# A gated cross-attention and quantised feed-forward block on one core: first chain over three engines, DMA transposes in the ramp, filler products on TensorE, one weight difference moved

## The chip, the cores and the metric

The kernel runs on one core of a Trainium2 chip. The metric is the device time of one execution in microseconds (us). Three runs of the kernel before gave 1214.18, 1214.28 and 1213.83 us; their median is 1214.18 us. TensorE is called PE in the profile, VectorE DVE, ScalarE ACT, GpSimd POOL and SyncE SP. SP issues all the transfers (SPq in the rows).

## What is computed

`x` and `ctx` are 8 x 512 x 1024 in float32. The first part adds a gated linear recurrence over time, the second a gated feed-forward layer whose activations and weights are rounded to integers of -127 to 127:

```python
x = x + tanh(g_xattn[0]) * wkv(time_decay, time_first, layernorm(x), ctx)
x = x + tanh(g_ffn[0]) * ffn(layernorm(x), w1, b1, w2, b2)

def ffn(h, w1, b1, w2, b2):
    h = dyn_quant_linear(h, w1, b1)      # one scale for all of h, one per row of w1
    h = gelu(h)
    return dyn_quant_linear(h, w2, b2)   # the same again
```

`wkv` is a recurrence in which `exp(k)` and `exp(k) * v` decay by a factor per channel and are summed over time; the output is the quotient of the two sums.

## The kernel before

The program has five instruction streams written by hand, one for each engine, which meet in semaphores. Each engine runs its stream in order. There is no scheduler: the order of the work is the order of the calls in `block.sync`, `block.gpsimd`, `block.scalar`, `block.vector` and `block.tensor`.

**Stage one, the recurrence** (about 25 to 329 us of the profile). Eight batches b, each of NT = 4 tiles of 128 time steps by 1024 channels, and for each batch NC = 8 steps s of 128 channels. PE transposes `exp(k) * v` and `exp(k)` (`kv_transpose`), DVE scans along time (`scan`, L901, L906), ACT forms the reciprocal (L712, L713), POOL multiplies (`divide`, L561), PE transposes back and adds x (`y_product`), ACT copies out (`y_out`, L696).

**The head** (0 to 25 us) is what has to happen before the first scan. The four tiles of x of batch 0 are loaded one by one (`load_x0`, L297), then ctx and batch 1. DVE takes mean and variance of all four tiles (`x_bn`, L924, and `x_moments`, L938). ACT takes `Ln` and `Exp` of the variance (`x_rsqrt`, L678 and L679), POOL refines the reciprocal root by a Newton step and forms the scale and offset of the exponent (`x_coefs`, L541 to L547), ACT computes dec, eu and lsc (L748 to L751) and then `exp_k` (L687), POOL multiplies tiles 0 and 1 of V by it (`ekv`, L556) and DVE tiles 2 and 3 (L994). DVE forms the scaled identity TGI (L999). PE waits for TGI and for all products and then makes the first eight transposes (`kv_transpose(0, 0, 0)`, L1331), of which the first scan has to wait for the last. The later batches take tiles 2 and 3 of the next batch's mean and variance on ACT (`x_sums`, L662, and `x_squares`, L670).

**The join** (329 to 348 us). DVE has the mean of the last batch's result (`x2_mean`), ACT squares it (L770), DVE takes largest values (L1010), POOL reduces over partitions (L590), and after two Newton steps on DVE `q_coef` is raised: the scale `qs` and offset `qo` of each tile are known. `evict_w1a(0..3)` (L956) copies the first four transposed pieces of w1 out of PSUM; two of them stand between the steps of that chain, two among the first roundings.

**The ramp** (348 to 418 us). NTB = 8 turns tb. Each multiplies G0 = 4 pieces of w1 by the 512 columns of turn tb: `ramp_product`, L1397, eight matmuls of 512 columns for each piece. Each turn needs the quantised x of its four tiles t, transposed. For each tile: ACT normalises in float32 (`normalise(k)`, L784), DVE adds and subtracts MAGIC and writes bf16 (`round_x`, L1039), PE transposes in eight steps (`xq_transpose`, L1331), DVE evicts (`evict_x`, L1043). ACT applies gelu to each product (`ramp_gelu`, L790), DVE takes the maximum (`ramp_max`, L1048), SP stores the result (`store_ramp`, L339). ACT normalises eight tiles ahead (AHEAD = 2 * NT) before its loop over turns, then one for each gelu. In PE's turn the four transposes of the next turn stand behind its products 0, 0, 1 and 2. The last two turns' DVE stream takes in `prep_w1` (L1054), on which the first transposes of the next stage's weights by DMA depend (`transpose_w1`, L348).

**Stage two** (418 to 807 us) is the rest of the first layer, `group_product` (L1423), with gelu, stores, and w2 prepared and transposed by DMA in its shadow. Towards its end DVE forms sixteen differences of quarters of w2 (`w2_form(t, c)`, L1152), since **stage three** (from 814 us) multiplies by a seven-product scheme: a block B of 256 rows takes products c11 (A11 B11 and A12 B21, L1467), HS1 TF1, HS2 TF2, S3 TF3, HS4 B22 and A22 TF4 (L1454).

**The border** (807 to 833 us) lies between the two. DVE takes the last two maxima (L1168), the overall maximum (L1186), POOL reduces it (L633), and ACT and DVE scale and round block 0 (`scale_h`, L845; `round_h`, L1200; DVE's share of the scaling is L1289), then DVE forms HS1, HS2, S3 and HS4 (`first_forms`, L1295 to L1306). SROW (L1311) follows, then DVE's rounds of block 1. SP loads part 4 of block 1 into a buffer that part 0 leaves, so only after DVE's round of part 0 of block 1, and so on for parts 5 to 7 (`load_h`, L410). ACT's stream for block 0 is: `seed` (L852), scale parts 0 to 3 of block 1, `copy_e5` (L857), scale parts 4 and 5, `copy_u2` (L862), scale parts 6 and 7. PE's product S3 TF3 of block 0 waits for `copy_u2`:

```python
                    pe.wait_ge(u2_ok, B + 1)
                    if first:
                        pe.wait_ge(hs_ready, 6)
                    product(2, s3, TF3, True)
```

Of the kernel before, what the change touches and what calls it, by code (L numbers as in the profile page):

```python
# [59 lines left out]
def flamingo_wkv_ffn(nc, x, ctx, g_xattn, g_ffn, time_decay, time_first, w1, b1, w2, b2, out):  # L60
# [30 lines left out]
    with ExitStack() as es:  # L91
# [74 lines left out]

        w1T0 = words(E_W, 2048).bitcast(BF16).rearrange("p (g c i) -> p g c i", g=G0, c=NC)
# [39 lines left out]
        def y_at(t, p):  # L207
# [20 lines left out]
        xn_ready, qb_ready, xq_T, xq_ready = (sem(n) for n in ("xn_ready", "qb_ready", "xq_T", "xq_ready"))  # L228
        mm1, gelu, h_max = sem("mm1"), sem("gelu"), sem("h_max")
# [25 lines left out]
        EKV_DVE = (2, 3)  # L255
# [4 lines left out]
        AHEAD = 2 * NT  # L260
# [7 lines left out]
                      (0, 2), (1, 2), (2, 2), (3, 2), (0, 3), (1, 3), (2, 3), (3, 3))  # L268
        G_ALL = RAMP_GELU + NG * (NI - G0) + 1
# [12 lines left out]
        with nc.Block() as block:  # L282
# [3 lines left out]
            def _(sp):  # L286
# [77 lines left out]

                for tb in range(NTB - 2):
                    store_ramp(tb, tb % 4)
                    if tb == 4:
                        for m in (4, 5):
                            sp.dma_start(W1F[m % 2], w1[m * P:(m + 1) * P, :]).then_inc(w1_ld[m % 2], 16)
# [8 lines left out]
                sp.wait_ge(h_max, G0 * (NTB - 1))  # L378
                load_w2(0)
# [131 lines left out]
            def _(pool):  # L511
# [19 lines left out]
                def x_coefs(b, par):  # L531
# [6 lines left out]
                    if not isinstance(b, int) or b > 0:  # L538
                        by_act = slice(NT * par + ACT_TILES[0], NT * par + NT)
                        nc.gpsimd.tensor_scalar(bnm[:, by_act, 0], m32[:, by_act], ROOT, 0.0, ALU.mult, ALU.add)  # L540
# [37 lines left out]
                x_coefs(0, 0)  # L578
                ekv(0, 1, 0, 0, (0, 1))
# [28 lines left out]
                pool.wait_ge(qb_ready, 6 * NT)  # L608
# [39 lines left out]
            def _(act):  # L648
# [8 lines left out]
                def x_sums(b, gen, par, tiles):  # L657
                    act.wait_ge(x_ld[par], 16 * gen)
# [14 lines left out]
                def x_rsqrt(b, par):  # L673
                    c = slice(NT * par, NT * par + NT)
                    if not isinstance(b, int) or b > 0:
                        stat.sync()
# [68 lines left out]
                act.wait_ge(memset_ok, 1)  # L745
                x_rsqrt(0, 0)
                act.wait_ge(const_dve, 1)
# [4 lines left out]
                exp_k(0, 0, 0, range(NT))  # L752
# [27 lines left out]
                nc.scalar.activation(y0, y0, ACT.Exp, scale=-0.5).then_inc(ylog_ready, 1)  # L780

# [14 lines left out]
                for k in range(AHEAD):  # L796
                    normalise(k)
                act.wait_ge(q_coef, 2)
                with act.Fori(0, NTB - 2) as tb:
                    for i in range(G0):  # L800
                        ramp_gelu(tb, i)
                        normalise(NT * tb + i + AHEAD)
                for tb in (NTB - 2, NTB - 1):
                    for i in range(G0):
                        ramp_gelu(tb, i)
                        if NT * tb + i + AHEAD < NTT:
                            normalise(NT * tb + i + AHEAD)

# [81 lines left out]
            def _(dve):  # L890
# [91 lines left out]
                for t in range(NT):  # L982
                    last_bn = x_bn(0, None, 0, t)
                x_moments(last_bn, 0, range(NT))
# [12 lines left out]
                dve.wait_ge(tanh_ok, 1)  # L997
                dve.wait_ge(ident_ok, 1)
                nc.vector.tensor_scalar(TGI, identf[:, :], tg[:, 0:1], None, ALU.mult).then_inc(tgi_ok, 1)  # L999
# [20 lines left out]
                evict_w1a(0)  # L1020
                dve.wait_ge(amr_ready, 1)
                nc.vector.tensor_scalar(ams, ams, (QMAX * QEPS) ** 2, None, ALU.max).then_inc(amr_ready, 1)
                dve.wait_ge(r2_ready, 1)
                newton(rs2[:, :], tq2[:, :], qs[:, :])
# [5 lines left out]
                own(nc.vector.tensor_tensor(y2c, y0, ams, ALU.mult))  # L1030
                own(nc.vector.tensor_scalar(sx, y2c, 1.0 / QMAX, None, ALU.mult))
                nc.vector.tensor_scalar(sc1[:, 0:G0], sw1[:, 0:G0], sx, None, ALU.mult).then_inc(q_coef, 1)
                evict_w1a(1)

                def round_x(k, t):
                    dve.wait_ge(xn_ready, k + 1)
                    ge(dve, xq_T, k - 1)
                    tb_x = arena[:, bass.ds(A_W + k * D, D)]
                    nc.vector.tensor_scalar(qb[:, t % 2, :], tb_x, MAGIC, -MAGIC, ALU.add, ALU.add).then_inc(qb_ready, 1)  # L1039

                def evict_x(tb, t):
                    dve.wait_ge(xq_T, NT * tb + t + 1)
# [16 lines left out]
                def ramp(tb, more):  # L1059


                    k = NT * (tb + 1)
                    evict_x(tb + 1, 0)
                    round_x(k + 2, 2)
                    evict_x(tb + 1, 1)
                    round_x(k + 3, 3)
                    ramp_max(tb, 0)
                    evict_x(tb + 1, 2)
                    if more:
                        round_x(k + 4, 0)  # L1070
                    else:
                        prep_w1(0, 0, 0, 1)
                    ramp_max(tb, 1)
                    evict_x(tb + 1, 3)
                    if more:
                        round_x(k + 5, 1)
                    else:
                        prep_w1(1, 1, 1, 1)
                    ramp_max(tb, 2)
                    ramp_max(tb, 3)  # L1080

                round_x(0, 0)
                round_x(1, 1)
                evict_w1a(2)
                evict_x(0, 0)
                round_x(2, 2)
                evict_x(0, 1)
                round_x(3, 3)
                evict_x(0, 2)
                round_x(4, 0)  # L1090
# [445 lines left out]
```

## Time and profile before

| | |
|---|---|
| median of 3 runs | 1214.18 us (1213.83 to 1214.28) |
| the profiled execution, its own time | 1213.08 us |
| its span, first to last instruction | 1211.0 us |
| mean granted clock of PE | 0.954 of full speed |
| PE busy | 1077.0 us (89% of the span), 5425 matmuls |
| DVE / ACT / POOL busy | 933.9 / 639.1 / 399.0 us |
| chain that ended last | PE 68%, DVE 14%, issue 9%, ACT 5%, POOL 2%, DMA 1% |

The profiled execution took 1213.08 us, of which 1211.0 us are the span and 2.1 us lie around it; it is 1.1 us shorter than the median of the runs. The chain that ended last is the work that, followed back from the last instruction, set the end. The clock is told as a share of 2.4 GHz: 1.00 is 2.4 GHz and 0.50 is 1.2 GHz. Times within the span start at its first instruction.

### The profile page before, as it was taken

How to read it: one execution, taken by the hardware profiler on the slowest of the kernel's cores; microseconds unless marked ns; L12 is line 12 of the kernel's file. 1: busy time of each engine (PE TensorE's matmuls, PEld its weight loads, DVE VectorE, ACT ScalarE, POOL GpSimd, SP SyncE). 2: the span in 40 equal slices, each digit the busy share in tenths (PEclk: the TensorE clock that was granted, in tenths of full speed). 3: DMA queues.
4: the chain of work that ended last, by engine and by line, in shares of the span. 5: the costliest groups of instructions: out<-in, count | busy, mean ns of one | idle time of the engine just before them, and what ended most of it. 6: DMA issues, size and time to landing. Idle time of an engine off the chain costs nothing.

```text
span 1211.0 us, 18316 instructions
## 1 busy us (share of the span) xinstructions
PE 1077.0 (89%) x5425; PEld 588.8 (49%) x5425; DVE 933.9 (77%) x1193; ACT 639.1 (53%) x952; POOL 399.0 (33%) x360
## 2 busy tenths in 40 slices
PE   1778767776669999999999999979999999999998
PEld 1667656665535544444444444433444444444443
DVE  5999999999778766655556464798788878887883
ACT  3788888886679533333333333344554355445530
POOL 2565565555400133323242223511131113112211
PEclk9888898888779999999999999989999999999999
DMA  7244445333113699997978889986777677767752
GB/s 278 90 147 182 178 169 208 130 147 139 43 57 110 205 301 306 304 307 242 293 221 276 261 274 280 291 288 215 279 271 247 248 278 266 249 248 281 260 191 104
DMA packets 183425, 268.36 MB, mean 222 GB/s; under 512 B 70320, under 2 KB 135904, under 8 KB 181600
## 3 DMA queue, kind: packets, MB, share of 16 engines
q1 hardware_dynamic: 183392, 267.97, 65.9%
q8 instruction: 15, 0.25, 0.1%
q14 instruction: 18, 0.15, 0.0%
HBM read 151.54 MB, written 100.66 MB: 208 GB/s over the span
## 4 chain that ended last, share of the span: by engine, by line
PE 68%; DVE 14%; issue 9%; ACT 5%; POOL 2%; DMA 1%; DVEq 0%; ACTq 0%; SPq 0%; POOLq 0%
PE psum L1423 30%; PE psum L1454 27%; DVE arena L901 5%; PE psum L1397 4%; PE psum L1467 4%; DVE arena L906 3%; PE psum L1331 2%; DVE bns L924 1%; ACT arena L705 1%; ACT arena L712 1%; PE psum L1354 1%; ACT arena L696 1%; DVE mx L960 1%; ACT arena L687 1%; POOL arena L561 1%
## 5 line engine op out<-in xcount | busy, mean ns | idle before, releaser
L1423 PE MATMUL psum<-arena 128*128 128x512 bf16 x1776 | 383.6, 379 | 0.0
L1454 PE MATMUL psum<-arena 128*128 128x512 f16 x1520 | 330.9, 379 | 1.8 <-ACT arena L862 1.8
L1423 PEld LDWEIGHTS psum<-arena 128*128 128x128 bf16 x1776 | 173.8, 98 | 209.3
L824 ACT ACTIVATE arena<-psum,cols,sc 128x1024 f32<-128x1024 f32 x111 | 133.6, 1204 | 251.4 <-PE psum L1423 238.4
L1454 PEld LDWEIGHTS psum<-arena 128*128 128x128 f16 x1520 | 148.7, 98 | 181.4 <-ACT arena L862 2.3
L1117 DVE TENSOR_REDUCE hmax<-arena 128x1024 f32 (+1 forms) x111 | 134.3, 1218 | 127.3 <-ACT arena L824 126.7
L845 ACT ACTIVATE arena<-arena,one 128x1024 f32<-128x1024 f32 x125 | 152.4, 1238 | 78.8 <-DMA arena<-h_spill 74.6
L639 POOL TENSOR_TENSOR arena<-arena 128x1024 f32<-128x1024 f32 x32 | 83.3, 2610 | 298.9 <-DMA arena<-x_spill 277.8
L901 DVE TENSOR_TENSOR_SCAN arena<-dec,psum 128x511 f32<-128x511 f32 x128 | 148.3, 1200 | 0.3 <-issue 0.3
L1200 DVE TENSOR_SCALAR arena<-arena 128x1024 f16<-128x1024 f32 x128 | 113.0, 888 | 42.2 <-ACT arena L845 42.1
L1331 PE MATMUL psum<-identf,arena 128*128 128x128 f32 x513 | 81.8, 311 | 62.4 <-DVE arena L906 30.5
L561 POOL TENSOR_TENSOR arena<-arena 128x512 f32<-128x512 f32 x64 | 81.3, 1270 | 118.9 <-ACT arena L713 118.2
L1358 PE MATMUL psum<-arena 128*128 128x128 f32 x512 | 75.9, 294 | 43.7 <-POOL arena L561 43.3
L523 POOL TENSOR_SCALAR arena<-arena,iw 128x1024 f32<-128x1024 f32 x32 | 35.8, 1118 | 228.8 <-DVE sc L1057 228.8
L1331 PEld LDWEIGHTS psum<-identf,arena 128*128 128x128 f32 x513 | 66.8, 160 | 70.3 <-DVE arena L906 42.7
L1358 PEld LDWEIGHTS psum<-arena 128*128 128x128 f32 x512 | 69.2, 204 | 56.0 <-POOL arena L561 53.9
L906 DVE SCALAR_TENSOR_TENSOR arena<-psum,eu,arena 128x1024 f32<-128x1024 f32 x64 | 82.2, 1284 | 3.4 <-PE psum L1358 0.7
L556 POOL TENSOR_TENSOR arena<-arena 128x512 f32<-128x512 f32 x62 | 78.1, 1281 | 1.4 <-ACT arena L687 1.4
L1354 PE MATMUL psum<-arena,identf 128*128 (+1 forms) x256 | 78.0, 459 | 0.0
L712 ACT ACTIVATE arena<-arena,lsc 128x512 f32<-128x512 f32 x64 | 46.3, 723 | 58.7 <-DVE arena L906 58.1
L525 POOL TENSOR_SCALAR arena<-arena 128x1024 f16<-128x1024 f32 (+1 forms) x64 | 68.5, 1071 | 12.5 <-POOL arena L523 12.5
L1467 PE MATMUL psum<-arena 128*128 128x512 f16 x272 | 64.1, 391 | 7.7 <-DVE arena L1200 7.0
(132 smaller groups left out, 1136.3 us busy)
## 6 DMA issues: line engine op xcount, KB each, us to landing
arena<-h_spill SPq DMA_DIRECT2D x128, 512.0 KB, 4.6
h_spill<-arena SPq DMA_DIRECT2D x112, 512.0 KB, 4.5
arena<-in_L_ffn_w_dram SPq DMA_DIRECT2D x36, 512.0 KB, 4.8
arena<-in_ctx_dram SPq DMA_DIRECT2D x16, 1024.0 KB, 11.8
x_spill<-arena SPq DMA_DIRECT2D x8, 2048.0 KB, 6.6
arena<-x_spill SPq DMA_DIRECT2D x32, 512.0 KB, 5.5
out_dram<-arena SPq DMA_DIRECT2D x32, 512.0 KB, 2.6
arena<-in_x_dram SPq DMA_DIRECT2D x7, 2048.0 KB, 8.0
```

The source lines that it names most:

```text
L561: nc.gpsimd.tensor_tensor(nd[:, 0, :], nd[:, 0, :], nd[:, 1, :], ALU.mult).then_inc(y_ready, 1)
L824: nc.scalar.activation(HST[slot].rearrange("p (a s) -> p a s", a=2), psum[:, 2 * (slot % 2):2 * (slot % 2) + 2, :], ACT.Gelu, scale=sc1[:, ...
L845: nc.scalar.activation(h_part(B, q8), h_part(B, q8), ACT.Identity, scale=ish, bias=magic_c).then_inc(hn_ready, 1)
L901: nc.vector.tensor_tensor_scan(out=STATE[:, a, 1:T], data0=dec[:, s:s + 1].to_broadcast([P, T - 1]), data1=kv[:, a, 0:T - 1], initial=0.0, ...
L906: nc.vector.scalar_tensor_tensor(out=ND[s % 2], in0=kv, scalar=eu[:, s:s + 1], in1=STATE[:, :, 0:T], op0=ALU.mult, op1=ALU.add).then_inc(n ...
L1117: nc.vector.tensor_reduce(hmax[:, bass.ds(RAMP_GELU + g, 1)], HST[slot], axis=AX, op=ALU.max, apply_absolute_value=True).then_inc(h_max, 1)
L1200: nc.vector.tensor_scalar(dst.rearrange("p t i s -> p i t s"), h_part(B, q8).rearrange("p i (t s) -> p i t s", t=2), -MAGIC, None, ALU.add ...
L1331: last = nc.tensor.transpose(dst(i), src(i), ident)
L1358: last = nc.tensor.matmul(y_at(t, p)[:, at:at + P], ND[s % 2][:, 0, t * P:(t + 1) * P], TGI, start=False, stop=True, skip_group_check=True)
L1423: last = nc.tensor.matmul(bank(2 * (slot % 2) + h), W1S[jj][:, c, :], xqT(2 * tg_ + h)[:, c, :], start=(c == 0), stop=(c == NC - 1))
L1454: last = nc.tensor.matmul(bank(k), lhs[:, i, :], rhs[:, i, :], start=(i == 0 and not onto), stop=(i == KH - 1), skip_group_check=onto)
L1467: last = nc.tensor.matmul(bank(0), lhs[:, i, :], rhs[:, i, :], start=(i == 0 and not onto), stop=(i == KH - 1), skip_group_check=onto)
```

## The change

1. **Head.** ACT takes sum and squares of tile 3 of batch 0 (`START_ACT`), DVE those of tiles 0 to 2 only. The refinement of the reciprocal root runs on DVE instead of POOL. TGI is formed before it. ACT runs the four first exponentials ahead of dec, eu and lsc. All four products of V with `exp(k)` are on DVE (`EKV_DVE`). PE's `first_transpose` transposes each tile of `exp(k)` and of V as it comes, and no longer waits for TGI before.
2. **Join.** The four `evict_w1a` move around `x2_mean(LAST)`; two steps of the first Newton refinement move ahead of the wait for POOL's reduction; DVE normalises tile 0 of turn 0 itself; ACT loads gelu's table ahead of the first normalise. PE, once w1's pieces are evicted, runs `WARM_X` = 30 matmuls of 512 columns into banks 0 to 3 that nobody reads. Turn 0's products are computed in two halves of 256 columns.
3. **Ramp.** ACT normalises tiles 1 to 7 ahead and then three tiles a turn; POOL normalises tile 3 of each turn from turn 2 on. Tiles 0 and 1 of turns 2 to 7 are rounded into SBUF (`x_stage`) and transposed by DMA (`transpose_x`), twelve transfers in all; tiles 3 and 2 go over PE and `evict_x` as before.
4. **Border.** `w2_form(4, 2)` moves from behind the maximum n = 14 to behind `first_forms`. PE runs `WARM` = 24 matmuls of 512 columns into bank 6, unread, between stage two and block 0.

```diff
-        EKV_DVE = (2, 3)
-        AHEAD = 2 * NT
+        EKV_DVE = tuple(range(NT))
+        START_ACT = NT - 1
+        AHEAD = 2
+        WARM_X = 30
+        WARM = 24
@@ SP
+                def transpose_x(tb, t):
+                    sp.wait_ge(qd_ready, 2 * (tb - 2) + t + 1)
+                    if tb > 2:
+                        sp.wait_ge(xq_tr[t], 16 * (tb - 2))
+                    sp.sem_inc(sp_steps, 1)
+                    sp.dma_start_transpose(xqT(tb)[:, :, t * P:(t + 1) * P], x_stage(tb, t)).then_inc(xq_tr[t], 16)
+
                 for tb in range(NTB - 2):
+                    for t in range(2):
+                        transpose_x(tb + 2, t)
                     store_ramp(tb, tb % 4)
@@ POOL
-                x_coefs(0, 0)
-                ekv(0, 1, 0, 0, (0, 1))
...
+                normalise(3 * NT - 1)
+                for tb in range(1, NTB - AHEAD):
+                    pool.wait_ge(gelu, G0 * tb + 1)
+                    normalise(NT * (tb + AHEAD) + NT - 1)
@@ ACT
+                x_sums(0, None, 0, (START_ACT,))
+                stat.sync()
+                x_squares(0, 0, (START_ACT,))
                 x_rsqrt(0, 0)
+                exp_k(0, 0, 0, range(NT))
...
-                exp_k(0, 0, 0, range(NT))
...
+                nc.scalar.preload_act_table_set("gelu_and_others")
...
-                for k in range(AHEAD):
+                for k in range(1, AHEAD * NT):
                     normalise(k)
@@ DVE
-                for t in range(NT):
+                for t in range(START_ACT):
                     last_bn = x_bn(0, None, 0, t)
...
+                dve.wait_ge(x2_max, NT * LAST)
+                evict_w1a(0)
+                evict_w1a(1)
                 x2_mean(LAST)
+                evict_w1a(2)
+                evict_w1a(3)
...
+                nc.vector.tensor_scalar(words(A_W, D), words(A_W, D), qs[:, 0:1], qo[:, 0:1], ALU.mult, ALU.add
+                                        ).then_inc(xn_dve, 1)
...
                 first_forms()
+                w2_form(4, 2)
                 dve.wait_ge(srow_raw, 1)
@@ PE
+                def first_transpose():
+
+                    for a, src, done in ((1, EK[0], ek_ready), (0, V[0], ekv_dve)):
+                        for t in range(NT):
+                            pe.wait_ge(done, t + 1)
+                            last = nc.tensor.transpose(bank(a)[:, t * P:(t + 1) * P], src[:, t, 0:P], identf[:, :])
+                    last.then_inc(kv_T, 1)
...
                     for i in range(G0):
                         ramp_product(tb, i)
-                        if more:
-                            for t in ((0, 1), (2,), (3,), ())[i]:
-                                xq_transpose(NT * (tb + 1) + t, t)
+                        if more and i in (0, 1):
+                            xq_transpose(tb + 1, NT - 1 - i)
...
+                pe.wait_ge(w1_ready, G0)
+                for n in range(WARM_X):
+                    nc.tensor.matmul(bank(n % G0), w1T0[:, n % G0, 0, :], w1T0[:, n % G0, 0:G0, :], start=True, stop=True)
                 pe.wait_ge(x2_max, NTT)
...
+                pe.wait_ge(w2f_ready, 10)
+                for i in range(WARM):
+                    nc.tensor.matmul(bank(6), B11[:, i % KH, 0:P], TF1[:, i % KH, :], start=True, stop=True)
                 block_product(0, 0)
```

Three places where the order moves. The first is ACT at the entry of the ramp, before the change; L784 is `normalise`, L790 `ramp_gelu`, and the rows from L799 on are the loop over turns:

```order
L784 ACTIVATE arena<-arena,qo,qs 128x1024 x8
L799 UNCONDITIONAL_BRANCH
L799 ISA
L790 ISA
L790 ACT_TABLE_LOAD
L790 ACTIVATE arena<-psum,cols,sc 128x512
L784 ISA x2
L784 ACTIVATE arena<-arena,qo,qs 128x1024
```

The same place with the change; L827 is `normalise` and L833 `ramp_gelu`:

```order
L823 ACT_TABLE_LOAD
L827 ACTIVATE arena<-arena,qo,qs 128x1024 x8
L833 ACTIVATE arena<-psum,cols,sc 128x512
L827 ACTIVATE arena<-arena,qo,qs 128x1024
L833 ACTIVATE arena<-psum,cols,sc 128x512
L827 ACTIVATE arena<-arena,qo,qs 128x1024
L833 ACTIVATE arena<-psum,cols,sc 128x512 x2
L846 UNCONDITIONAL_BRANCH
```

The table load stands once, ahead of the loop over turns and of the normalises, and no longer in each turn of the loop.

The second is PE between the products of turn 0 and turn 1. Before, L1397 are products and L1331 the transposes of the next turn's tiles:

```order
L1397 MATMUL psum<-arena 128x512 [waits xq_ready,w1_ready]
L1397 MATMUL psum<-arena 128x512 x7
L1331 MATMUL psum<-identb,arena 128x128 [waits xq_ready,qb_ready]
L1331 MATMUL psum<-identb,arena 128x128 x7
L1331 MATMUL psum<-identb,arena 128x128 [waits xq_ready,qb_ready]
L1331 MATMUL psum<-identb,arena 128x128 x7
L1397 MATMUL psum<-arena 128x512 x8
```

With the change, turn 0 ends and turn 1 begins like this; L1501 is the second half of turn 0, L1492 a product, L1418 a transpose:

```order
L1501 MATMUL psum<-arena 128x256 [waits xq_ready]
L1501 MATMUL psum<-arena 128x256 x31
L1418 MATMUL psum<-identb,arena 128x128 [waits xq_ready,qb_ready]
L1418 MATMUL psum<-identb,arena 128x128 x7
L1418 MATMUL psum<-identb,arena 128x128 [waits xq_ready,qb_ready]
L1418 MATMUL psum<-identb,arena 128x128 x7
L1492 MATMUL psum<-arena 128x512 [waits gelu,xq_ready]
L1492 MATMUL psum<-arena 128x512 x7
L1418 MATMUL psum<-identb,arena 128x128 [waits xq_ready,qb_ready]
L1418 MATMUL psum<-identb,arena 128x128 x7
L1492 MATMUL psum<-arena 128x512 [waits gelu]
```

Behind a product there is now one group of eight transposes at most, and behind products 2 and 3 of a turn none.

The third is DVE in the border, with the change; L1392 is the last of `first_forms`, L1239 is `w2_form`, L1398 SROW and L1286 the rounds of block 1:

```order
L1392 TENSOR_TENSOR arena<-arena 128x1024 [waits hs_ready]
L1392 TENSOR_TENSOR arena<-arena 128x1024
L1239 TENSOR_TENSOR arena<-arena 128x16x128 [waits w2f_ready]
L1398 TENSOR_SCALAR arena<-arena,one 128x1024 [waits srow_raw]
L1286 TENSOR_SCALAR arena<-arena 128x4x2x128 [waits h_st3,hn_ready,h_st2,srow_ok]
L1286 TENSOR_SCALAR arena<-arena 128x4x2x128 [waits hn_ready] x3
```

Before, the row of `w2_form` isn't there: SROW follows the last form, and the difference stands just before the last two maxima.

## Rows read from the trace of the kernel before

**Rows 1.** Windows: busy time by engine, with PEclk, DMA share and GB/s.
```profile
329.00:348.20 19.20, 5.80 (x48) 4.51 (x46) 16.37 (x39) 14.17 (x20) 1.02 (x2) 0.59 0.27 109
...
807.00:833.30 26.30, 16.80 (x65) 6.72 (x64) 24.02 (x40) 15.60 (x16) 1.47 (x2) 0.81 0.75 262
```

**Rows 2.** Timeline of the head: start us, us, engine, line, operation, what it waited for.
```profile
12.88 0.30 ACT L678 ACTIVATE lv<-bnm,one 128x4 f32<-128x4 f32 x1 [5.48 <-DVE bnm L938]
...
13.64 0.20 POOL L541 TENSOR_SCALAR rt<-bnm 128x4 f32<-128x4 f32 x1 [11.67 <-ACT rstd L679]
...
16.24 4.34 ACT L687 ACTIVATE arena<-arena,kb,rstd 128x512 f32<-128x512 f32 x6 [2.09 <-POOL kb L547]
...
23.18 3.67 PE L1331 MATMUL psum<-identf,arena 128*128 128x128 f32 x16 [11.53 <-DVE arena L999]
...
35.12 1.04 ACT L662 ACTIVATE arena<-arena 128x1024 bf16<-128x1024 f32 x1
...
36.16 1.13 ACT L670 ACTIVATE arena<-arena,m 128x1024 bf16<-128x1024 f32 x1
```

**Rows 3.** Chain that ended last, 10 to 23 us: start us, us, what.
```profile
10.92 1.30 DVE bns L924 x2
...
18.57 0.69 DVE arena L994
...
20.17 1.75 DVE arena L994
```

**Rows 4.** Timeline of the join and of turn 0.
```profile
338.08 0.16 DVE L918 TENSOR_TENSOR one<-one 128x1 f32<-128x1 f32 x1
...
339.63 9.16 ACT L784 ACTIVATE arena<-arena,qo,qs 128x1024 f32<-128x1024 f32 x8 [1.88 <-DVE qo L1029]
...
348.21 3.60 PE L1397 MATMUL psum<-arena 128*128 128x512 bf16 x8 [1.39 <-DVE arena L956]
...
356.93 3.62 PE L1397 MATMUL psum<-arena 128*128 128x512 bf16 x16
```

**Rows 5.** Windows of 2 us in which PE's clock changes.
```profile
350.00:352.00 2.00, 2.00 (x11) 0.90 (x10) 0.00 (x0) 0.00 (x0) 0.00 (x0) 0.56 0.00 0
...
808.00:810.00 2.00, 0.00 (x0) 0.00 (x0) 2.00 (x4) 0.14 (x1) 0.00 (x0) 0.79 1.09 386
```

**Rows 6.** Timeline of a turn of the ramp.
```profile
377.76 1.06 PE L1331 MATMUL psum<-identb,arena 128*128 128x128 bf16 x16
378.33 1.28 ACT L790 ACT_TABLE_LOAD   x1
...
378.66 1.89 PE L1397 MATMUL psum<-arena 128*128 x8
...
380.31 1.23 ACT L784 ACTIVATE arena<-arena,qo,qs  x1
...
380.38 0.61 PE L1331 MATMUL psum<-identb,arena 128*128 128x128 bf16 x8
...
380.94 0.68 DVE L1048 TENSOR_REDUCE hmax<-arena  x1
```

**Rows 7.** The DMA transposes of w1 (L348): from issue to landing, us.
```profile
DMA to landing us min/median/max: 3.1/3.1/9.8
```

**Rows 8.** Timeline of the border.
```profile
808.23 1.22 DVE L1152 TENSOR_TENSOR arena<-arena 128x2048 f16<-128x2048 f16 x1
...
814.02 6.25 PE L1467 MATMUL psum<-arena 128*128 128x512 f16 x16 [7.00 <-DVE arena L1200]
...
824.41 7.07 PE L1454 MATMUL psum<-arena 128*128 128x512 f16 x32
```

**Rows 9.** Chain that ended last, 824 to 834 us.
```profile
825.44 1.31 DVE arena L1200 x2
...
826.77 4.75 DMA arena<-h_spill
...
831.54 1.24 ACT arena L845
...
833.32 2.76 PE psum L1454 x12
```

More of the change, by code:

```diff
@@ L378, in _ @@
                 sp.wait_ge(h_max, G0 * (NTB - 1))
+                for t in range(2):
+                    sp.wait_ge(xq_tr[t], 16 * (NTB - 2))
                 load_w2(0)
@@ L606, in w2_piece, with normalise @@
                     return W2F[:, k // 2, (k % 2) * D:(k % 2 + 1) * D]
-                pool.wait_ge(qb_ready, 6 * NT)
+                def normalise(k):
+                    xt = words(A_W + k * D, D)
+                    nc.gpsimd.tensor_scalar(xt, xt, qs[:, k:k + 1], qo[:, k:k + 1], ALU.mult, ALU.add
+                                            ).then_inc(xn_pool, 1)
+                pool.wait_ge(x2_st, 16 * 7)
+                pool.wait_ge(x2_st7, 16)
+                pool.wait_ge(q_coef, 1)
+                normalise(3 * NT - 1)
+                for tb in range(1, NTB - AHEAD):
+                    pool.wait_ge(gelu, G0 * tb + 1)
+                    normalise(NT * (tb + AHEAD) + NT - 1)
+                for t in range(2):
+                    pool.wait_ge(xq_tr[t], 16 * (NTB - 3))
                 round_w1(0, 0, 0, 0)
@@ L1079, in ramp @@
                     ramp_max(tb, 2)
+                    if more:
+                        round_pe(tb + 2, 2)
                     ramp_max(tb, 3)
-                round_x(0, 0)
-                round_x(1, 1)
-                evict_w1a(2)
+                round_pe(0, 0)
+                round_pe(0, 1)
                 evict_x(0, 0)
-                round_x(2, 2)
+                round_pe(0, 2)
                 evict_x(0, 1)
-                round_x(3, 3)
+                round_pe(0, 3)
                 evict_x(0, 2)
-                round_x(4, 0)
+                own(nc.vector.tensor_tensor(y2c, y0, ams, ALU.mult))
+                own(nc.vector.tensor_scalar(sx, y2c, 1.0 / QMAX, None, ALU.mult))
+                nc.vector.tensor_scalar(sc1[:, 0:G0], sw1[:, 0:G0], sx, None, ALU.mult).then_inc(q_coef, 1)
+                round_pe(1, 0)
                 evict_x(0, 3)
-                evict_w1a(3)
-                round_x(5, 1)
-                with dve.Fori(0, NTB - 2) as tb:
+                round_pe(1, 1)
+                for t in range(NT):
+                    evict_x(1, t)
+                    if t < 2:
+                        round_pe(1, t + 2)
+                round_dma(2, 0)
+                round_dma(2, 1)
+                round_pe(2, 3)
+                round_pe(2, 2)
+                for i in range(G0):
+                    ramp_max(0, i)
+                with dve.Fori(1, NTB - 2) as tb:
                     ramp(tb, True)
```

159 lines of the change are left out of this document (106 added, 53 removed).

## Prediction

> **What bounds the kernel now.** I read the page first: PE carries 68% of the chain that ended last and is busy 89% of the span. Then windows cut at the kernel's stages. Stages two and three keep PE full, so time can come only from the stretches where PE is thin: the head, the join and the border. In the join PE is busy 5.8 of 19.2 us at a mean clock of 0.59, in the border 16.8 of 26.3 us at 0.81 [rows 1]. The ramp between them is full of PE work, so there only less work helps. Then the timeline of each of these stretches, for which wait ends last. All times below are of the profiled execution, 1213.08 us; the median of the runs is 1214.18 us, 1.1 us more, and I apply the sum to the median.
>
> **Head: 5.7 us less.** Before, the first scan starts when eight of the sixteen transposes of [rows 2] are made: these start at 23.18 us, released by DVE's TGI, and the eight take 1.98 us, to 25.2 us. The new chain, step by step. Tile 3 of x is what comes last: DVE's statistics of it start at 10.92 us [rows 3], straight when it lands. ACT's sum and square of a tile take 1.04 and 1.13 us [rows 2], about 2.5 us with the reads of the sums and one wait of an instruction for its predecessor. So the variance is ready at 13.4 us, where before ACT began at 12.88 us: this part alone loses 0.5 us. Ln and Exp and the handover take what they took before, 12.88 to 13.5 us, now to 14.0 us. The refinement took POOL from 13.64 to ACT's start at 16.24 us [rows 2]; on DVE a step of that size takes 0.16 us [rows 4], 0.2 us with its handover, so eight end near 15.5 us. ACT's exponentials go at 4.34/6 = 0.72 us each [rows 2]: the fourth is out at 18.4 us. DVE's product of a tile is between 0.69 us, the first, and 1.75 us, the second, which ran beside POOL's [rows 3]. POOL has no product there any more, so I take 0.69; the fourth ends at 19.2 us and PE's last transpose at 19.5 us. That is 5.7 us earlier than 25.2. With 1.75 us a product it would be 15.5 + 0.72 + 7 + 0.3 = 23.5, a gain of 1.7; that is the low end. The high end is 6.2, if the half microsecond lost on ACT is not. Dec, eu and lsc run while DVE multiplies. What follows in stage one is data-bound only by semaphores, so it shifts as a whole.
>
> **Join and turn 0: 0.9 us less.** The chain to `q_coef` gains two steps of 0.2 us on DVE and loses 0.3 to 0.4 us, since `evict_w1a(1)` now stands in front of `x2_mean`: nothing. ACT's normalises went at 9.16/8 = 1.15 us each from 339.63 us on [rows 4]. Now DVE does tile 0 itself, and tiles 1 and 2 come from ACT at 340.8 and 342.0 us. Tiles 0 and 1 are evicted and tile 2 is transposed about 344.8 us, and the first half of turn 0 can start there instead of at 348.21 us. The question is at which clock. The 30 filler products start when the last piece of w1 is evicted, about 331.3 us, and at 2.4 GHz last 30 x 0.216 = 6.5 us (an eighth of a product of [rows 6] each), to 338. Then PE has nothing but three short groups of transposes for 6 us. Before, PE was idle from 807.0 us and the clock fell near 809.2 us (0.79 over 808 to 810) [rows 5]. So I take it that the clock is at 1.2 GHz again at 344.8 us, and rises about 3.5 us later, as it did before, 348.21 to 351.8 us (0.56 over 350 to 352) [rows 5]. The first 32 matmuls then end at 350.0 us. Transposes, two roundings and evictions follow, and DVE's rounding of tile 1 of turn 1 keeps PE waiting 1 us; the second half takes 3.5 us, to 355.8 us; transposing and evicting the last two tiles of turn 1 takes 1.9 us. Turn 1 starts at 357.7 us. Before, it started at the middle of the x16 of [rows 4], 356.93 + 1.73 = 358.6. If the clock holds, turn 1 starts at 354.9 (gain 3.7); if it rises one microsecond later, at 358.3 (gain 0.3).
>
> **Turns 1 to 6: 5.9 us less.** A product takes 380.38 - 378.66 = 1.73 us and eight transposes (378.66 - 377.76)/2 = 0.45 us [rows 6]. Before a turn was 4 x 1.73 + 4 x 0.45 = 8.7 us, and six turns and a short wait 52.7 us, up to 411.4. Now it is 4 x 1.73 + 2 x 0.45 = 7.8, six turns 46.8 us. The others must keep up. ACT had a table load of 1.28 us, and four pairs of gelu and normalise, to 8.6 us [rows 6]; without the load, which the order shows once outside the loop, and with three normalises, 6.1 us. DVE has ten operations of 0.68 us at most [rows 6] instead of twelve: under 7 us, less than PE. POOL has one normalise. The DMA transposes are the open cost: DVE rounds tile 1 of turn tb + 2 at 6.6 us in turn tb, and PE wants it at 15.6, so 9 us are free. The transposes of w1 landed in 3.1 to 9.8 us [rows 7]. I take 3.1 to 5, as the ramp's queue is light: hidden. At 9.8 a turn would be (6.6 + 9.8)/2 = 8.2 us, and 2.4 of the 5.9 us gone. Turn 7 has no transposes, before or now.
>
> By the trace the transposes are hidden wherever they are made. The Trainium skill's page "VectorE: DVE Perf Modes", in "The three transpose paths", speaks against the step: 128x128 takes TensorE 390 ns and the DMA crossbar 1309 ns. Eight in a row would by that be an estimated 10.5 us, a turn (6.6 + 10.5)/2 = 8.55, and the term 1.4 instead of 5.9 us. The rows of w1, which are transposes of the same size, measured 3.1 us in the median, so here the row decides.
>
> **Border: 2.1 us more.** Without `w2_form(4, 2)` (1.22 us, 1.13 to the next) [rows 8] the maxima and all of block 0's rounding come 1.1 us earlier. The 24 filler products start right at 807.0 us, so c11's first sixteen run at 2.4 GHz and not in 6.25 us [rows 8]; they end at 817.1 (820.3 less 1.1 and less the 2.8 that the clock cost, and 0.7 of waiting for DVE's roundings). With the copy by ACT (0.7) and 48 matmuls of 0.216 us, PE reaches the end of HS2 TF2 at 828.2 us, where before it was 824.41 + 7.07 = 831.5 [rows 8]. But PE's next product started at 833.32 us for another reason: rounds of block 1 (825.44) on DVE, part 5's transfer (826.77, 4.75 us), ACT's scaling of it (831.54) with `copy_u2` queued behind [rows 9]. And this chain starts behind `first_forms`, into which the moved difference is put again: 1.1 us earlier, 1.2 us later. So PE starts there at 833.4 us as before and waits 5.2 us instead of 1.8. In a wait of 7 us the clock fell after 2.2 us [rows 5], so I expect it to fall here, and what comes behind is bound by PE to the end. A cold start cost 6.25 - 3.45 = 2.8 us here, and in turn 0 about 1.8 us (3.6 us at half speed) [rows 4, 5, 8]. I take 2.0, nearer the start whose matmuls nothing held up, and 0.1. Bounds: nothing lost and nothing won (0), and 2.9.
>
> **Sum.** -5.7 - 0.9 - 5.9 + 2.1 = -10.4; 1214.2 - 10.4 = 1203.8 us.
>
> **Rivals.**
> *The clock does better.* The border's wait doesn't cost the clock, or the filler products hold it through the join. For: PE's clock held through the wait of 1.8 us before block 0's fourth product. Against: 2.2 us of idle was enough at 807. One of them gives 1201.7 or 1201.0, both 1198.9.
> *The gain of the head stays in stage one.* If batch 1's data or the clock's changes in stage one set the pace, the 5.7 us come back as waits before x2: 1209.5. Against: DVE leads the chain through stage one. Part of it, 1.7 instead of 5.7, gives 1207.8.
> *The ramp keeps 8.7 us a turn*, as DVE beside POOL's normalise or the crossbar is slower than its rows: 1209.7; by the crossbar price of the page it would be 1208.3.
> *Slower than before*: the DMA transposes land late in every turn. A turn is then (6.6 + L)/2 for a landing time L, since a rounding is two turns ahead of its use. The other terms are worth -4.5, so the kernel gets slower by 0.2% (2.4 us) from a turn of 7.8 + 12.8/6 = 9.9 us, L = 13.3 us. At L = 14 a turn is 10.3 and the time 1218.8 us. For: twelve transfers with four stores of 256 KB a turn on the same queue. Against: longest landing 9.8 [rows 7], at a fuller queue.
> *The change doesn't do what it says*: the table load could come back in each turn. ACT would then need 7.4 us, still under 7.8, and the time is the same.
>
> **How the numbers follow.** The forecast with its own spread (1201.5 to 1206.5) has 0.52, better clock 0.2, head kept or halved 0.12, ramp at its old pace 0.1, slower 0.03; 0.03 is left for what I don't see, most of it near no change. The first four are faster by over 0.2% (2.4 us), about what a measurement of this kernel can tell from no change: 0.95, 0.02 and 0.03. Range 1198.5 to 1209.0: it takes in the clock rivals and the halved head and leaves out the far ends.
>
> **What would show it.** First scan at 19.5 us. 30 unread matmuls at about 0.22 us from 325.6 us on (5.7 earlier), then clock 0.5 in the first half of turn 0. Turns 7.8 us apart without an ACT table load in between; DMA transposes in 5 us, with no PE wait for them. Block 0: PE idle about 5 us before its product with TF3, clock 0.5 behind it. I am wrong if the first scan starts after 21 us, if a turn is over 8.2 us, or if the border from stage two's last product to that product isn't 26.3 us long, within one.

## The result, and the profile after

The changed kernel takes 1201.57 us, the median of four runs (1199.46 to 1204.44), where the kernel before took 1214.23 us in the same comparison (1213.83 to 1214.28). The ratio is 0.9898 with an interval of 0.9874 to 0.9922. A second series of five runs gave 1202.94 us (1201.15 to 1204.52), ratio 0.9913 (0.9898 to 0.9927). So the change is worth between 9 and 15 us, 10.6 us by one series and 12.4 by the other. The forecast was 1203.8 us, in a range of 1198.5 to 1209.0.

The profiled execution took 1203.02 us: 1201.2 us of span, mean granted clock 0.961. Against the profiled one of before the span is 9.8 us shorter, and five marks of the two traces say where.

| mark | before | after | earlier by |
|---|---|---|---|
| first scan | 25.26 | 19.81 | 5.45 |
| `x2_mean`, the end of stage one | 329.02 | 324.03 | 4.99 |
| start of turn 1 | 358.66 | 352.89 | 5.77 |
| start of stage two | 418.29 | 406.68 | 11.61 |
| fourth product of block 0 | 833.32 | 821.76 | 11.56 |

The last 1.7 us, from 11.56 to 9.8, are lost in that fourth product.

**Head.** The timeline of the changed kernel's head; columns as in [rows 2], where POOL and ACT held the same chain:

```profile
10.55 1.06 ACT L702 ACTIVATE arena<-arena 128x1024 bf16<-128x1024 f32 x1 [3.44 <-issue]
...
13.09 0.30 ACT L717 ACTIVATE lv<-bnm,one 128x4 f32<-128x4 f32 x1
...
13.78 0.15 DVE L1040 TENSOR_SCALAR bnm<-m 128x1 f32<-128x1 f32 x1 [2.66 <-ACT rstd L718]
...
15.03 0.17 DVE L1047 TENSOR_SCALAR kb<-kb 128x4 f32<-128x4 f32 x1
...
15.32 2.93 ACT L726 ACTIVATE arena<-arena,kb,rstd 128x512 f32<-128x512 f32 x4 [1.70 <-DVE kb L1047]
...
16.24 2.73 DVE L1057 TENSOR_TENSOR arena<-arena 128x512 f32<-128x512 f32 x4 [0.31 <-ACT arena L726]
...
18.30 1.33 PE L1465 MATMUL psum<-identf,arena 128*128 128x128 f32 x5 [0.23 <-ACT arena L726]
...
19.74 0.16 DVE L945 COPY arena<-psum 128x2 f32<-128x2 f32 x1 [0.76 <-PE psum L1465]
```

The logarithm begins 0.2 us later than before (13.09 and 12.88), since ACT takes tile 3's statistics. From then on all is faster: eight small steps on DVE end at 15.20, the exponentials start at 15.32 instead of 16.24, and DVE's four products take 2.73 us in one row, 0.68 each, with none of POOL's beside them. Before, DVE's two took 1.7 us each beside POOL's:

```profile
18.57 3.35 DVE L994 TENSOR_TENSOR arena<-arena 128x512 f32<-128x512 f32 x2 [5.10 <-ACT arena L687]
```

In the changed kernel the last row of PE tells what comes last: the transposes of the fourth exponential and of all four V tiles stand together at the end, x5 in 1.33 us, since PE's stream takes the exponentials first.

**Join and turn 0.** PE's timeline, and windows across it (the columns of [rows 1]):

```profile
325.64 6.65 PE L1521 MATMUL psum<-arena 128*128 128x512 bf16 x30 [1.20 <-DVE arena L1002]
336.13 1.13 PE L1418 MATMUL psum<-identb,arena 128*128 128x128 bf16 x16 [3.85 <-DVE arena L1110]
...
338.95 6.17 PE L1501 MATMUL psum<-arena 128*128 128x256 bf16 x32
...
347.40 3.66 PE L1501 MATMUL psum<-arena 128*128 128x256 bf16 x32
...
352.89 1.90 PE L1492 MATMUL psum<-arena 128*128 128x512 bf16 x8 [0.94 <-DVE arena L1121]
```

```profile
334.00:336.00 2.00, 0.00 (x0) 0.00 (x0) 1.90 (x5) 1.65 (x3) 0.00 (x0) 1.00 0.00 0
336.00:338.00 2.00, 1.13 (x16) 0.91 (x16) 1.81 (x4) 2.00 (x3) 0.00 (x0) 0.81 0.03 8
...
341.00:343.00 2.00, 2.00 (x11) 1.38 (x10) 0.91 (x3) 2.00 (x3) 0.00 (x0) 0.50 0.00 0
343.00:345.00 2.00, 2.00 (x15) 1.59 (x14) 0.00 (x0) 0.69 (x1) 0.00 (x0) 0.73 0.00 0
```

The thirty unread products take 6.65 us, 0.22 each. Then PE waits 3.85 us for DVE's first roundings. The clock is still 1.00 in that gap and through the transposes that end it, and falls at about 337.2 us (0.81 over 336 to 338). At 0.50 (1.2 GHz) the first half of turn 0 takes 6.17 us; the second, as many matmuls at 2.4 GHz, takes 3.66.

**Ramp.** A turn on PE, then a window that is one turn, before and after, and the landing of the DMA transposes of x:

```profile
370.30 0.61 PE L1418 MATMUL psum<-identb,arena 128*128 128x128 bf16 x8
370.75 1.89 PE L1492 MATMUL psum<-arena 128*128 x8
...
372.92 5.34 PE L1492 MATMUL psum<-arena 128*128 x24
378.10 0.61 PE L1418 MATMUL psum<-identb,arena 128*128 128x128 bf16 x8
```

```profile
369.07:377.76 8.69, 8.69 (x65) 4.92 (x64) 7.35 (x13) 8.66 (x10) 0.00 (x0) 1.00 0.37 123
...
370.30:378.10 7.80, 7.80 (x49) 4.03 (x48) 6.34 (x11) 6.39 (x7) 1.20 (x1) 1.00 0.76 202
```

```profile
DMA to landing us min/median/max: 3.0/3.2/6.1
```

The turn is 7.80 us and PE fills it; no row of PE waits, and the trace has no ACT table load between 334.2 us and the end of the ramp. ACT is busy 6.39 us of it and DVE 6.34, so both have over a microsecond left. Before, ACT was busy 8.66 us of a turn of 8.69: it had as little to spare as PE. Taking work from PE alone could therefore not have shortened a turn; the table load (1.28 us) and the normalise that went to POOL (1.23 us) had to leave ACT, or at least one of them.

**Border.** PE's timeline (against [rows 8]), the end of the chain of waits (against [rows 9]), and the clock in windows:

```profile
795.24 5.34 PE L1630 MATMUL psum<-arena 128*128 128x512 f16 x24
801.54 1.04 PE L1586 MATMUL psum<-arena 128*128 128x512 f16 x4 [0.96 <-DVE arena L1286]
...
806.65 3.63 PE L1586 MATMUL psum<-arena 128*128 128x512 f16 x16 [0.67 <-ACT psum L898]
810.12 7.07 PE L1573 MATMUL psum<-arena 128*128 128x512 f16 x32
821.76 12.22 PE L1573 MATMUL psum<-arena 128*128 128x512 f16 x48 [4.58 <-ACT arena L908]
```

```profile
812.35 1.14 DVE arena L1239
813.49 0.68 DVE arena L1398
...
815.51 4.45 DMA arena<-h_spill
...
819.98 1.24 ACT arena L891
821.22 0.49 ACT arena L908
```

```profile
821.00:823.00 2.00, 1.24 (x4) 0.53 (x5) 2.00 (x2) 2.00 (x4) 2.00 (x2) 0.73 0.38 154
823.00:825.00 2.00, 2.00 (x6) 0.62 (x5) 2.00 (x1) 1.08 (x1) 1.67 (x1) 0.50 0.74 205
```

c11 now goes at DVE's pace at 2.4 GHz, and PE has done the first three products at 817.2, 14.3 us before it had done them in the old trace (824.41 + 7.07), of which 11.6 are the shift of the whole stage. But `copy_u2` still ends the wait: the moved difference (L1239), SROW, two rounds, a transfer of 4.45 us, a scaling. PE waits 4.58 us instead of 1.84, the clock falls to 0.50, and 48 products take 12.22 us where at full speed they took 10.53.

### The profile page after: what moved, and what is told of

Its sections match the earlier page's. It is cut to its first block, busy times and chain, and to the rows that moved or that the text cites. A ratio compares the mean times of both kernels' runs of the same rounds, so it can differ in the third digit from the quotient of the medians.

```text
span 1201.2 us, 18223 instructions
## 1 busy us (share of the span) xinstructions
PE 1085.3 (90%) x5415; PEld 594.4 (49%) x5415; DVE 931.5 (78%) x1189; ACT 628.2 (52%) x944; POOL 402.3 (33%) x357
## 4 chain that ended last, share of the span: by engine, by line
PE 69%; DVE 11%; issue 9%; ACT 5%; POOL 3%; DMA 2%; SPq 1%; ACTq 0%; DVEq 0%; POOLq 0%
PE psum L1542 28%; PE psum L1573 27%; DVE arena L947 4%; PE psum L1586 4%; PE psum L1492 4%; DVE arena L952 3%; PE psum L1418 2%; PE psum L1441 1%; DMA arena<-arena 1%; ACT arena L751 1%; ACT arena L744 1%; POOL arena L587 1%; POOL arena L582 1%; PE psum L1501 1%; PE psum L1445 1%
## 5 line engine op out<-in xcount | busy, mean ns | idle before, releaser
L1573 PE MATMUL psum<-arena 128*128 128x512 f16 x1520 | 332.5, 380 | 4.6 <-ACT arena L908 4.6
L1286 DVE TENSOR_SCALAR arena<-arena 128x1024 f16<-128x1024 f32 x128 | 115.8, 909 | 41.7 <-ACT arena L891 41.6
L1418 PE MATMUL psum<-identf,arena 128*128 128x128 f32 x505 | 82.1, 316 | 48.6 <-DVE arena L952 27.7
L587 POOL TENSOR_TENSOR arena<-arena 128x512 f32<-128x512 f32 x64 | 81.4, 1272 | 113.1 <-ACT arena L752 112.4
L1418 PEld LDWEIGHTS psum<-identf,arena 128*128 128x128 f32 x505 | 67.9, 163 | 55.1 <-DVE arena L952 40.3
L582 POOL TENSOR_TENSOR arena<-arena 128x512 f32<-128x512 f32 x60 | 75.2, 1276 | 17.9 <-ACT arena L726 17.9
L552 POOL TENSOR_SCALAR arena<-arena 128x1024 f16<-128x1024 f32 (+1 forms) x64 | 68.7, 1073 | 12.5 <-POOL arena L550 12.5
L898 ACT ACTIVATE psum<-psum 128x512 f32<-128x512 f32 x16 | 9.3, 582 | 109.0 <-PE psum L1586 109.0
```

What stands on the lines that cost most here:

```text
L587: nc.gpsimd.tensor_tensor(nd[:, 0, :], nd[:, 0, :], nd[:, 1, :], ALU.mult).then_inc(y_ready, 1)
L1286: nc.vector.tensor_scalar(dst.rearrange("p t i s -> p i t s"), h_part(B, q8).rearrange("p i (t s) -> p i t s", t=2), -MAGIC, None, ALU.add ...
L1418: last = nc.tensor.transpose(dst(i), src(i), ident)
L1573: last = nc.tensor.matmul(bank(k), lhs[:, i, :], rhs[:, i, :], start=(i == 0 and not onto), stop=(i == KH - 1), skip_group_check=onto)
```

## The experiments

Each kernel was timed in rounds against the kernel before. Times are medians; differences are worked from the ratio and 1214 us.

**The parts alone.** Three kernels are the kernel before with one part of the change, the fourth is the changed kernel without the border's part. In short:

```diff
# head alone
+        EKV_DVE = tuple(range(NT))
+        START_ACT = NT - 1
# join and ramp alone
+        AHEAD = 2
+        WARM_X = 30
+                        transpose_x(tb + 2, t)
# border alone; the changed kernel has these lines taken out in the fourth
+        WARM = 24
-                                 14: ((4, 2),)}.get(n, ()):
+                w2_form(4, 2)
```

> The kernel before with only the head's part of the change. My theory: the 5.5 us by which the first scan starts earlier (25.2 to 19.7 us) pass through stage one whole, since it is held together by semaphores alone: 1208.7 us, with the first scan at 19.7 us and x2_mean of the last batch about 5.5 us earlier than 329.0 us. Rival (the gain stays in stage one, by batch 1's data or by the clock): a scan at 19.7 us too, but x2_mean within 2 us of 329.0 and 1212 us or more.

> The kernel before with only the join's and the ramp's part. My theory: 0.9 us at turn 0 and 5.9 us over turns 1 to 6 (8.7 to 7.8 us each): 1207.4 us. Rival: the ramp's gain needs the head's, or only some turns are shorter: 1210 us or more. A second one: the filler products hold the clock to the first half of turn 0, then 1204.6 us.

> The kernel before with only the border's part (one difference moved behind first_forms, 24 filler products). My theory: PE still starts S3 TF3 of block 0 some 26.3 to 26.5 us after stage two's last product, waits about 5 us before it, and loses 1.7 to 2.8 us of clock behind it: 1216.2 us, slower than before. Rival (the earlier start of block 0 is worth something, as the part is made for): 1212.5 us or less.

> The changed kernel without the border's part. My theory: 1.8 to 2.1 us faster than the changed kernel in the same rounds, with a wait of 1.8 us before S3 TF3 and the clock at 1.00 behind it. Rival: the border's part gains, and this is slower than the changed kernel by 1 us or more. Since runs of the changed kernel differ by 5 us among themselves, this also tells whether that spread goes with the border or with the rest.

| kernel | us (runs) | ratio | against before |
|---|---|---|---|
| head alone | 1208.58 (6) | 0.9960 (0.9946 to 0.9975) | -4.9 us |
| join and ramp alone | 1204.93 (5) | 0.9924 (0.9912 to 0.9937) | -9.2 us |
| border alone | 1214.64 (11) | 1.0013 (1.0004 to 1.0023) | +1.6 us |
| changed, without the border's part | 1202.04 (4) | 0.9897 (0.9883 to 0.9911) | -12.5 us |

All three parts add up to -4.9 - 9.2 + 1.6 = -12.5 us, against -12.4 and -10.6 for the whole. Head, and join and ramp, add up to -14.1 us; the kernel with just these gave -12.5. Each interval is about 1.5 us to either side, so neither sum is refuted. The head holds its gain to the end. Join and ramp give 2.4 us more than the forecast's 6.8. The border's part costs 1.6 us alone (0.5 to 2.8), but taking it out of the changed kernel gives nothing that can be told: 0.9897 against 0.9898 and 0.9913. The 1.8 to 2.1 us that I had expected from it are neither seen nor excluded. PE's rows of block 0's first and fourth product show what happened in the traces. First, border alone:

```profile
811.36 1.04 PE L1468 MATMUL psum<-arena 128*128 128x512 f16 x4 [0.57 <-DVE arena L1200]
...
831.50 12.22 PE L1455 MATMUL psum<-arena 128*128 128x512 f16 x48 [4.50 <-ACT arena L863]
```

Then the head alone:

```profile
810.90 5.89 PE L1491 MATMUL psum<-arena 128*128 128x512 f16 x16 [8.68 <-DVE arena L1217]
...
829.78 10.53 PE L1478 MATMUL psum<-arena 128*128 128x512 f16 x48 [1.78 <-ACT arena L865]
```

And the changed kernel without the border's part:

```profile
803.21 4.95 PE L1585 MATMUL psum<-arena 128*128 128x512 f16 x16 [8.67 <-DVE arena L1286]
...
822.47 12.22 PE L1572 MATMUL psum<-arena 128*128 128x512 f16 x48 [3.10 <-ACT arena L907]
```

In the last one the clock rose sooner within c11, 4.95 us instead of 6.25 [rows 8]; PE came 1.3 us earlier for the same chain, waited 3.10 us instead of 1.84, and the clock fell without the edit. So in this one execution the 1.7 us were lost all the same. That it comes from the other parts being in is not shown: the same sixteen matmuls took 5.89 us with the head alone and 5.68 with join and ramp alone, the wait was 1.78 and 1.88 us there, and the clock held.

**The same kernel again, and without the unread products.** The changed kernel went along as a control, beside two that differ in one number each: `WARM = 0` (no unread products in the border) and `WARM_X = 0` (none in the join).

> The changed kernel itself, as the control of the three beside it: 1201.6 us, its executions between 1199.5 and 1204.5 us. If the spread comes from where the clock falls and rises, the stretches that PE binds (turns of the ramp, blocks of stage three) measure the same here as in its first profile to 0.1 us, and the join, the border and stage one carry the difference.

> The changed kernel with WARM = 0: no filler products ahead of block 0, the moved difference stays. My theory: c11's first sixteen matmuls run at 1.2 GHz and end 3 us later, but S3 TF3 of block 0 starts at the same distance from stage two's end (26.4 us), as DVE, the transfer and ACT set it; PE waits 1.8 us instead of 4.6 and the clock holds, so it is 1.7 us faster than the changed kernel. Rival: the filler products pay, and it is 1 us or more slower.

> The changed kernel with WARM_X = 0: no filler products in the join. My theory: the clock is down at turn 0 with them or without (they end 4 us before the first rounded tile), so turn 1 starts within 0.5 us of the same distance from x2_mean (28.9 us) and the time is the same within 1 us. Rival: the filler products shorten the time at 1.2 GHz in turn 0, and it is 1.5 to 3 us slower without.

Without the border's: 1201.66 us, ratio 0.9907 (0.9890 to 0.9924). Without the join's: 1202.26 us, 0.9906 (0.9891 to 0.9922). The control: 0.9913 (0.9898 to 0.9927). The intervals overlap, so the unread products buy nothing that these runs can tell; a difference of 2 us would not show. In the trace without the border's, PE goes into c11 at 1.2 GHz:

```profile
800.62 5.25 PE L1586 MATMUL psum<-arena 128*128 128x512 f16 x16 [7.60 <-DVE arena L1286]
806.55 3.63 PE L1586 MATMUL psum<-arena 128*128 128x512 f16 x16 [0.67 <-ACT psum L898]
...
820.82 12.22 PE L1573 MATMUL psum<-arena 128*128 128x512 f16 x48 [3.74 <-ACT arena L908]
```

From c11's first matmul to the next product are 5.93 us, with the unread products in the first profile of the changed kernel 5.11 (801.54 to 806.65). The 0.8 us come off the wait in front of the fourth product, 3.74 instead of 4.58, and from c11's first matmul to the fourth product it is 20.2 us in both. My expectation for this kernel, a wait of 1.8 us and a clock that holds, was wrong: it took c11 to end 3 us later, and it was 0.8. The cold c11 took 5.25 us, not 6.25 again, and with the clock up it goes at the pace of DVE's rounds and not at PE's.

In the control the unread products did not even buy that:

```profile
793.95 5.34 PE L1630 MATMUL psum<-arena 128*128 128x512 f16 x24
801.64 5.36 PE L1586 MATMUL psum<-arena 128*128 128x512 f16 x16 [2.35 <-DVE arena L1286]
```

```profile
802.00:804.00 2.00, 2.00 (x7) 0.53 (x5) 2.00 (x4) 2.00 (x2) 0.00 (x0) 0.56 1.01 389
```

PE waited 2.35 us for DVE's first round instead of 0.96, the clock fell to 0.50 about when c11 began, and the next product came 6.04 us after c11's first matmul, later than without the unread products. My expectation for the control was that what PE binds measures the same as in the first profile, and that the join, the border and stage one carry the difference; so it was (turn 7.80 us, stage two 388.7 us in both; stage one 0.6 us and the join 0.9 us shorter, the border 1.2 us longer). Its time was 1202.94 us, where I had 1201.6, and its executions lay between 1201.15 and 1204.52.

In the join, without its unread products:

```profile
336.68 1.86 PE L1418 MATMUL psum<-identb,arena 128*128 128x128 bf16 x16 [11.09 <-DVE arena L1110]
...
339.90 4.92 PE L1501 MATMUL psum<-arena 128*128 128x256 bf16 x32
```

```profile
338.00:340.00 2.00, 1.47 (x15) 1.20 (x13) 2.00 (x4) 2.00 (x3) 0.27 (x1) 0.50 0.00 0
...
342.00:344.00 2.00, 2.00 (x19) 1.68 (x16) 0.50 (x1) 2.00 (x2) 0.00 (x0) 0.88 0.00 0
```

PE had been idle for 11 us, the clock had been low since about 329 us, and yet the first half of turn 0 took 4.92 us, less than the 6.17 behind thirty unread products: the clock rose at about 342.5 us, 2.6 us behind the half's start, where in the changed kernel it rose at 344.1, 5.1 us behind it. In the control, with its unread products, the half took 4.88 us. So the half varies from execution to execution (4.32, 4.75, 4.88, 4.88, 4.92, 6.16 and 6.17 us in the seven traces that have this join), and the one without unread products lies among the others. In the two long ones the clock was still up through the first sixteen transposes (1.13 us); in the others they took 1.36 to 1.87 us, so the clock had fallen earlier, and it rose earlier too.

**The chain of the border, shortened.** In the changed kernel, the difference of w2 and SROW move behind block 1's first four rounds and three forms, so that the transfer that follows the rounds is issued earlier.

```diff
@@ DVE, block 1's rounds
+                        if first:
+                            w2_form(4, 2)
+                            dve.wait_ge(srow_raw, 1)
...
                 first_forms()
-                w2_form(4, 2)
-                dve.wait_ge(srow_raw, 1)
```

> The changed kernel with w2_form(4, 2) and SROW moved behind DVE's first four rounds and three forms of block 1, where DVE waited for ACT. My theory: the chain DVE, transfer, ACT, copy_u2 starts 1.9 us earlier, S3 TF3 starts 24.5 us after stage two's end, PE waits 2.7 us; 1.9 us faster than the changed kernel if the clock falls all the same and 3.6 us if it holds. Rival (the transfers of parts 4 and 5 are bound by something else than their issue): no gain.

```profile
818.78 12.22 PE L1574 MATMUL psum<-arena 128*128 128x512 f16 x48 [2.82 <-ACT arena L908]
```

The border is 24.46 us long from stage two's last product to the fourth product, where the changed kernel had 26.36 and the control 27.60. From c11's first matmul on it is 18.46 us, where all five traces with the difference moved and this order had 20.1 to 20.2. That is the chain, shown by shortening it. The wait fell to 2.82 us, and the clock fell all the same. The time was 1200.81 us, ratio 0.9901 (0.9884 to 0.9918), 1.5 us better than the control by the ratios; the two intervals overlap, so the gain is seen in the trace and not established by the runs.

## Why the prediction was right, step by step, and where it missed

The direction, the order of the terms and the range held; some steps inside them missed. Term by term:

**Head, forecast -5.7.** Measured -5.45 at the first scan, -4.99 at the end of stage one, -4.9 in the runs of the head alone. Three things inside it were off. The 0.69 us for DVE's first product beside POOL was a misreading: the row of [rows 3] is only the piece of it that lies on the chain, and by the timeline both products took 3.35 us, 1.7 each. The trace of before thus gave no example of 0.69 for this product; that it takes 0.68 without POOL's was a guess that held, and the low end of 1.7 us a product was the only measured size. ACT's statistics cost 0.2 us, not 0.5. PE's last transpose ended at 19.6, not 19.5, because its stream takes the four exponentials first. Of the 5.45 us another 0.46 are not there at the end of stage one, whose length differs by more than that between traces (302.5 to 304.2 us from first scan to `x2_mean`), so I put no cause to it. The rival in which stage one keeps the gain is out.

**Join, forecast -0.9.** The profiled execution has -0.78, with the steps that were told: products from 325.6 us, a gap, clock 0.50 in the first half. That the size fits is partly luck, for two sizes were off and cancel. The first half began 14.9 us behind `x2_mean`, 0.9 earlier than forecast, and took 6.17 us where the forecast had 5.2 (344.8 to 350.0). Here the step failed that fixed the clock's rise at 3.5 us behind the start, as in [rows 5]: it came at 5.1 us in the profiled execution and at 2.6 us in the trace without the join's unread products. Of the six other traces with this join five are better, with 4.32 to 4.92 us for the half, and there turn 1 begins 27.0 to 28.0 us behind `x2_mean` instead of 28.9. The old join varies too: 29.6 us before, 29.8 with the border alone, 30.7 with the head alone. On the average of the traces the join is thus worth some 2 us and not 0.9, which could be about half of the 2.4 us by which join and ramp alone beat the forecast. It isn't shown there: that kernel's own profiled execution, 1207.00 us, was the slowest of its five and has the long half, 6.16 us. The rest stays open.

**Turns 1 to 6, forecast -5.9.** Measured -5.84 (11.61 - 5.77), turn 7.80 us. PE lost two groups of transposes a turn, and ACT, which had been as full as PE, the table load and a normalise. The transfers landed in 3.0 to 6.1 us, within the 9 us there are, and PE waited for none. By the price in the Trainium skill's page "VectorE: DVE Perf Modes", "The three transpose paths", eight squares in a row would have taken an estimated 10.5 us; the rows disagree, a whole tile of 128x1024 landed in 3.2 us in the median. What the transfers did take is queue time: the DMA share of a turn is 0.76 in the window above, and it was 0.37. Whether the table load in each turn, had it stayed, would have mattered was not tried; by the busy times ACT would have had 6.39 + 1.28 = 7.67 us of work in a turn of 7.80.

**Border, forecast +2.1.** In the profiled execution +1.7: the wait was 4.58 us (forecast 5.2), the distance 26.36 us (26.3), the clock fell as forecast. Alone the part costs 1.6 us. What the edit does is the same in all traces. From c11's first matmul to the fourth product it is 20.1 to 20.2 us with the difference moved and 18.8 to 19.3 us without, and c11 starts earlier by about as much. **The weak point of this term is what it is compared with**: I counted the fall of the clock against a kernel before whose clock holds there. With head, join and ramp changed and the border left alone the clock fell in the one trace there is, so how much of the 2.1 us the edit costs in the whole kernel stays open.

One term was overlooked. The distance of 26.3 us from stage two's last product to the fourth product was named as a sign, within one. The first profile keeps it, and so does the border alone (25.9); the control and the two kernels without unread products have 27.6 to 27.8. In front of the border ACT's last full gelu waits for a store to land, in the control longer than before:

```profile
804.07 1.20 ACT L824 ACTIVATE arena<-psum,cols,sc 128x1024 f32<-128x1024 f32 x1 [2.61 <-DMA h_spill<-arena]
```

```profile
793.64 1.20 ACT L870 ACTIVATE arena<-psum,cols,sc 128x1024 f32<-128x1024 f32 x1 [5.08 <-DMA h_spill<-arena]
```

Where ACT waits for PE alone, it is idle for 2.25 us there. The idle time was 2.6 us before, 3.6 in the first profile and 4.3 to 6.0 with the head alone, with join and ramp alone, with both, in the control and in the two kernels without unread products. By the distances, 1.1 to 1.6 us of what was won ahead of the border are waited off there: in the control stage two ends 12.9 us earlier than before, and the fourth product starts 11.6 us earlier. Why the stores land later was not tried.

Over the traces the clock held through waits of 1.78, 1.84 and 1.88 us in front of the fourth product and fell in those of 2.82 to 4.58 us.

So the kernel gains 0.2 to 2.0 us more than forecast, by the two ratios. The border's term and the clock in turn 0 are of that size, and the store in front of the border works against them; how much is whose, the runs don't tell. The slower rival, late transposes, needed a landing of 13.3 us; the longest was 6.1.

## What to carry to other kernels

Give the engine that bounds a stage less work before you tune what feeds it, and look for the engine that is nearly as full: two groups of transposes moved to a lightly used transfer queue gave 5.8 us, about all that their PE rows said, because ACT, full to 8.66 of 8.69 us, lost work in the same edit. Work that only keeps TensorE busy has to be measured as a removal, in the whole kernel; here a block of 30 products bought nothing that showed in turn 0, and one of 24 bought 0.8 us in one trace, which a later wait took back, and nothing in the control. And price an edit against the kernel it will run in, and in more than one trace: the changed kernel kept its clock into block 0 in one execution and lost it in another.

## What was not expected of the hardware

Three rows of the changed kernel's border, DVE's and POOL's:

```profile
819.97 2.49 DVE L1286 TENSOR_SCALAR arena<-arena 128x1024 f16<-128x1024 f32 x1 [1.23 <-ACT arena L891]
822.38 2.85 DVE L1308 TENSOR_TENSOR arena<-arena 128x1024 f16<-128x1024 f16 x1
```

```profile
819.57 5.11 POOL L676 TENSOR_TENSOR arena<-arena 128x1024 f32<-128x1024 f32 x2 [20.46 <-DVE arena L1302]
```

A DVE round takes 0.69 us elsewhere in this border, and the operation of the second row took 0.68 in the border of before, where it ended ahead of POOL's. Each of them ends 0.3 to 0.6 us after one of POOL's two (at about 822.1 and 824.7). The Trainium skill's page "SBUF — State Buffer", "Who interferes with whom", says that the two engines share one port pair, that a DVE instruction with two inputs in SBUF contends with a GpSimd instruction that reads SBUF, and that a DVE instruction in a two-port mode and a GpSimd instruction block each other for the whole of the one that was issued first. The rows fit it. Even a DVE operation of one element per partition did so, in turn 0: 1.09 us at 339.80, beside POOL's normalise from 339.70 to 340.89, where such steps took 0.16 us in the same stretch.
